# One root for all node tiles, slots made during the key sums, two turning banks, and the tail trip ahead of the cast

## What was changed

Four things are altered.

1. The tables and scratch tiles in `w_adj` get places of their own, so the loads no longer wait for the edge rows to be free. DVE takes the sums of all 25 tiles, ACT makes one root of them, and DVE then scales all tiles; before, each step had its root, and ACT's Sign passes stood behind the fifth.
2. The seven loads of the first layer's weights and biases are issued by ACT at its start, and not by SyncE between the stores and the loads of the tables.
3. `make_slots` is put ahead of DVE's wait for PE's key sums (`k4_used`), and the slots are turned through two PSUM banks in turn, not one.
4. In layer 1 `adjacency_in(b + 1)` (the cast) comes behind tile b's tail trip and not ahead of it.

```diff
-        e_i32 = scratch(TR, 0, 4)[:, 0:TC * B].bitcast(I32)
-        e_f32 = scratch(TR, 8, 4)[:, 0:TC * B]
-        range_t = scratch(NB, 0, 16)
-        t_most = scratch(B, 16, 4)[:, 0:NT]
-        t_min, t_max, t_msk, t_val, t_iot = (range_t[:, NT * i:NT * i + NT] for i in range(5))
+        e_i32 = scratch(TR, 0, TC * B).bitcast(I32)
+        e_f32 = scratch(TR, 1000, TC * B)
+        t_most = scratch(B, 2000, NT)
+        t_msk, t_val, t_min, t_max, t_iot = (scratch(NB, at, NT) for at in (0, 800, 2800, 3600, 4400))
+        bn_all = cut(6400, NB * 6).rearrange("p (b n) -> p b n", n=6)
...
+        slot_ps = ((ps_agg, agg_full, agg_free), (ps_t[1], t_act[1], t_free[1]))
...
             sp.dma_start(tile_max, st_max[:, :]).then_inc(tables_stored, 16)
-            sp.dma_start(wqkvs[:, :, 0:3 * D], wview(a["L0_mix_W_qkv"])).then_inc(l_w0, 16)
...
-            sp.dma_start(b_tmp, row(a["L0_mix_b_out"])).then_inc(l_w0, 16)
-
             sp.wait_ge(tables_stored, 32)
-
-            take(sp, tables_made)
...
             def gather(layer, b, feat, before):
                 if layer == 0 and b + 2 < NB:
                     slots_in(b + 2)
-                if layer == 1 and b + 1 < NB:
-                    adjacency_in(b + 1)
...
                         bass.IndirectOffsetOnAxis(ap=idx_tail[:, 0:1], axis=0)).then_inc(tail_full, 16)
+                if layer == 1 and b + 1 < NB:
+                    adjacency_in(b + 1)
...
                     for i in range(G):
-                        take(pe, agg_free)
+                        ps, full, free = slot_ps[(G * g + i) % 2]
+                        take(pe, free)
...
-                        last.then_inc(agg_full, 1)
+                        last.then_inc(full, 1)
...
-                        take(act, agg_full)
+                        ps, full, free = slot_ps[n % 2]
+                        take(act, full)
                         if n >= 2:
                             act.wait_ge(slot_stored[n % 2], 16 * (n // 2))
-                        chain(act.activation(slot_out[n % 2], ps_agg[:, 0:3 * SL], ACT.Copy))
-                        act.sem_inc(agg_free, 1)
+                        chain(act.activation(slot_out[n % 2], ps[:, 0:3 * SL], ACT.Copy))
+                        act.sem_inc(free, 1)
...
-            with act.Fori(0, NS):
-                root(sd[:, :])
+            act.dma_start(wqkvs[:, :, 0:3 * D], wview(a["L0_mix_W_qkv"])).then_inc(l_w0, 16)
...
+            act.dma_start(b_tmp, row(a["L0_mix_b_out"])).then_inc(l_w0, 16)
+            root(sd_all)
             act.wait_ge(most_loaded, 16)
...
             dve.sem_inc(tables_made, 1)
-            dve.wait_ge(tables_stored, 32)
-            dve.sem_inc(scratch_free, 1)
-            dve.sem_inc(tables_made, 1)
-
             chain.restart()
             for s in range(NS):
                 dve.wait_ge(step_got[s], 16)
-                for i in range(G):
-                    last = dve.bn_stats(bn6[:, i, :], x_big[:, s * G + i, :])
+                for b in range(G * s, G * s + G):
+                    last = dve.bn_stats(bn_all[:, b, :], x_big[:, b, :])
                 chain(last)
...
+            chain(last)
+            chain(ts(sd_all, mv_all[:, :, 1], LN_EPS, None, ALU.add))
+            root()
+            chain(dve.reciprocal(rs_all, sd_all))
+            for s in range(NS):
+                for b in range(G * s, G * s + G):
+                    last = ts(xg[:, b, 0:D], x_big[:, b, :], mv_all[:, b, 0:1], rs_all[:, b:b + 1], ALU.subtract, ALU.mult)
                 chain(last)
                 dve.sem_inc(feat0_full, 1)
...
+                make_slots(CSR.get(s, ()))
                 take(dve, k4_used)
-                make_slots(CSR.get(s, ()))
                 chain.restart()
```

More of the change, by code:

```diff
@@ L261, in scratch @@
         def scratch(rows, at, n):
-            return w_adj[0:rows, 257 * at:257 * (at + n)]
-        e_i32 = scratch(TR, 0, 4)[:, 0:TC * B].bitcast(I32)
-        e_f32 = scratch(TR, 8, 4)[:, 0:TC * B]
-        range_t = scratch(NB, 0, 16)
-        t_most = scratch(B, 16, 4)[:, 0:NT]
-        t_min, t_max, t_msk, t_val, t_iot = (range_t[:, NT * i:NT * i + NT] for i in range(5))
+            return w_adj[0:rows, at:at + n]
+        e_i32 = scratch(TR, 0, TC * B).bitcast(I32)
[3 more added lines that the diff above has]
+        bn_all = cut(6400, NB * 6).rearrange("p (b n) -> p b n", n=6)
+        mv_all = cut(6600, NB * 2).rearrange("p (b n) -> p b n", n=2)
+        sd_all, rs_all = cut(6700, NB), cut(6750, NB)
         l_edge, l_w0, l_wh, l_l1, l_c, l_bc, l_b1 = (
@@ L275, in program @@
         const_full = sem("consts_made")
-        tables_made, tables_stored, tables_loaded, tile_iota, scratch_free, tabs_ready = (
+        tables_made, tables_stored, tables_loaded, tile_iota, tabs_ready = (
             sem(n) for n in ("range_tables_made", "range_tables_stored", "range_tables_loaded", "tile_numbers_made",
-                             "edge_rows_free", "block_tables_ready"))
+                             "block_tables_ready"))
         feat0_full, feat0_stored = sem("feat0_made"), sem("feat0_stored")
@@ L562, in _ @@
                     pool.dma_start(marks[k:k + 1, :], pad_rows[0:1, 0:D]).then_inc(y_landed[layer][i], 16)
-            take(pool, scratch_free)
             pool.iota(t_iot, [[1, NT]], base=0, channel_multiplier=0,
                       allow_small_or_imprecise_dtypes=True).then_inc(tile_iota, 1)
-            take(pool, scratch_free)
             take(pool, first_tiles)
@@ L832, in turn_slots @@
                     for i in range(G):
-                        take(pe, agg_free)
+                        ps, full, free = slot_ps[(G * g + i) % 2]
+                        take(pe, free)
                         for n in range(5):
-                            o = ps_agg[:, SL * min(n, 2):SL * min(n, 2) + SL]
+                            o = ps[:, SL * min(n, 2):SL * min(n, 2) + SL]
                             mm(o, slot_src[:, i, n, SL:3 * SL], ident_b[0:B, 0:SL], n < 3, False)
                             last = mm(o, slot_src[:, i, n, 0:2 * SL], ident_b[0:B, SL:2 * SL], False, n in (0, 1, 4))
-                        last.then_inc(agg_full, 1)
+                        last.then_inc(full, 1)
             def hidden(w):
@@ L1230, in experts @@
                         chain.restart()
-            with act.Fori(0, NS):
-                root(sd[:, :])
+            act.dma_start(wqkvs[:, :, 0:3 * D], wview(a["L0_mix_W_qkv"])).then_inc(l_w0, 16)
+            act.dma_start(wqkvs[:, :, 3 * D:4 * D], wview(a["L0_gnn_W_self"])).then_inc(l_w0, 16)
+            act.dma_start(wo[:, :, :], wview(a["L0_mix_W_out"])).then_inc(l_w0, 16)
+            act.dma_start(b1_col[:, 0:KC], a["L0_mix_b_qkv"][2 * D:3 * D].rearrange("(c p) -> p c", p=128)).then_inc(l_w0, 16)
+            act.dma_start(bias0[:, 0:3 * D], row(a["L0_mix_b_qkv"])).then_inc(l_w0, 16)
+            act.dma_start(bias0[:, 3 * D:], row(a["L0_gnn_bias"])).then_inc(l_w0, 16)
+            act.dma_start(b_tmp, row(a["L0_mix_b_out"])).then_inc(l_w0, 16)
+            root(sd_all)
             act.wait_ge(most_loaded, 16)
@@ L1445, in _ @@
                 dve.wait_ge(step_got[s], 16)
-                for i in range(G):
-                    last = dve.bn_stats(bn6[:, i, :], x_big[:, s * G + i, :])
+                for b in range(G * s, G * s + G):
+                    last = dve.bn_stats(bn_all[:, b, :], x_big[:, b, :])
                 chain(last)
[L1449 to L1457, removed]
+                for b in range(G * s, G * s + G):
+                    last = dve.bn_aggr(mv_all[:, b, :], bn_all[:, b, :])
+            chain(last)
[3 more added lines that the diff above has]
+            for s in range(NS):
+                for b in range(G * s, G * s + G):
+                    last = ts(xg[:, b, 0:D], x_big[:, b, :], mv_all[:, b, 0:1], rs_all[:, b:b + 1], ALU.subtract, ALU.mult)
                 chain(last)
```

## The computation

```python
xn = layernorm(x)
x = x + (xn @ W_self + segment_sum((xn @ W_nb)[src] * w[:, None], dst) + b) \
      + l0_mix(xn)              # q and k squared and normalised, kv = k2.T @ v over all nodes
x = x + l0_ffn(layernorm(x))    # hidden 1024, top-1 of 8 experts
xn = layernorm(x)
h = segment_sum((xn * out_degree**-0.5)[src], dst) * in_degree**-0.5
x = x + elu(h @ W + b) + l1_mix(xn)      # linear attention, feed-forward 1024, two layernorms
x = x + l1_ffn(layernorm(x))    # top-2 of 8 experts of 512
```

## The kernel as it stood

| | |
|---|---|
| time, median of 3 runs | 3253.57 us (3252.06 to 3257.29) |
| profiled execution | 3254.87 us, span 3253.3 us |
| granted TensorE clock, mean of the span | 0.853 of full speed |
| busy PE / weight load / DVE / ACT / GpSimd | 2475.9 / 1974.8 / 1165.7 / 1081.4 / 593.7 us |
| chain that ended last | PE 52%, DMA 20%, unknown 11%, ACT 4%, DVE 4% |
| costliest group | L721 matmuls of `xg` with `w_adj`, x2500, 658.4 us |

### Profiler output for the unedited kernel

How to read it: one execution, slowest core, us unless ns; L and a number is a source line. 1 busy time by engine, 2 the same in 40 slices (tenths; PEclk the granted TensorE clock), 3 DMA queues, 4 the chain that set the end, 5 groups by cost and what they waited for, 6 DMA issues and landing times.

```text
span 3253.3 us, 39165 instructions
## 1 busy us (share of the span) xinstructions
PE 2475.9 (76%) x11905; PEld 1974.8 (61%) x11906; DVE 1165.7 (36%) x2489; ACT 1081.4 (33%) x1985; POOL 593.7 (18%) x482
## 2 busy tenths in 40 slices
PE   0766599989889798864899266787878787944887
PEld 0343588877868677653788144556555565633676
DVE  4333477754544545421000432023232424230111
ACT  2222277756555556511333211021212121112222
POOL 1520011100100101021121000311213121223544
PEclk9877599999898989976899687888878787866999
DMA  3221111110110201033222232312121221043443
GB/s 121 78 73 36 32 41 41 38 59 24 60 37 15 69 29 61 22 110 91 78 65 69 95 124 56 87 40 66 42 65 44 65 53 55 25 104 76 93 82 64
DMA packets 162715, 202.07 MB, mean 62 GB/s; under 512 B 59800, under 2 KB 131119, under 8 KB 162580
## 3 DMA queue, kind: packets, MB, share of 16 engines
q0 software_dynamic: 75168, 89.11, 11.7%
q1 hardware_dynamic: 77312, 102.40, 9.5%
q10 hardware_dynamic: 10100, 8.87, 0.9%
HBM read 108.51 MB, written 93.74 MB: 62 GB/s over the span
## 4 chain that ended last, share of the span: by engine, by line
PE 52%; DMA 20%; another core or an unknown queue 11%; ACT 4%; DVE 4%; SPq 3%; issue 3%; POOL 1%; ACTq 1%; DVEq 0%; POOLq 0%
PE bank L721 48%; DMA agg_rows<-agg_t 15%; PE bank L727 4%; DMA arena<-agg_rows 3%; POOL w_adj L571 1%; SPq L493 1%; ACT arena L1236 1%; ACT t L1126 1%; SPq L397 1%; SPq L486 1%; DMA rows_b<-arena 0%; DMA out_rows<-arena,ids_cur 0%; ACT w_qc L1165 0%; DVE arena L1842 0%
## 5 line engine op out<-in xcount | busy, mean ns | idle before, releaser
L721 PE MATMUL bank<-xg,w_adj 125*125 125x256 f32 (+1 forms) x2500 | 658.4, 402 | 10.8 <-POOLq L72 10.8
L721 PEld LDWEIGHTS bank<-xg,w_adj 125*125 125x125 f32 x2500 | 459.3, 196 | 76.0 <-issue 12.1
L721 PEld LDWEIGHTS bank<-arena,row_hot 128*125 128x125 f32 x3200 | 432.9, 202 | 80.7 <-issue 60.2
L721 PE MATMUL bank<-arena,row_hot 128*125 128x100 f32 x3200 | 439.6, 285 | 41.5 <-remote 19.8
L727 PE MATMUL bank<-ident,arena 125*128 125x125 f32 (+1 forms) x650 | 145.0, 348 | 361.2 <-remote 263.9
L721 PE MATMUL bank<-t,w_h 128*128 128x250 f32 (+1 forms) x1184 | 331.2, 433 | 15.4 <-remote 10.4
L727 PEld LDWEIGHTS bank<-ident,arena 125*128 125x128 f32 (+1 forms) x650 | 88.9, 173 | 414.5 <-issue 409.8
L1164 ACT ACTIVATE w_adj<-bank 125x200 f32<-125x200 f32 x400 | 216.2, 540 | 275.9 <-PE bank L721 267.9
L1523 DVE TENSOR_TENSOR row_hot<-iota_all,arena 128x2000 f32<-128x2000 f32 x100 | 223.8, 2238 | 232.3 <-PE bank L721 226.2
L721 PEld LDWEIGHTS bank<-t,w_h 128*128 128x128 f32 x1184 | 233.3, 202 | 110.4 <-issue 58.6
L721 PE MATMUL bank<-w_adj,arena 128*125 128x256 f32 x1024 | 241.1, 393 | 0.0
(11 more groups left out here) (314 smaller groups left out, 3020.0 us busy)
## 6 DMA issues: line engine op xcount, KB each, us to landing
sorted_in<-pad_rows POOLq DMA_DIRECT2D x16, 878.4 KB, 16.7
arena<-sorted_in SPq DMA_DIRECT2D x49, 251.0 KB
counts<-count_a SPq DMA_DIRECT2D x13, 781.2 KB
count_a<-counts POOLq DMA_DIRECT2D x13, 781.2 KB, 7.8
counts<-w_qc SPq DMA_DIRECT2D x12, 781.2 KB
w_qc<-counts POOLq DMA_DIRECT2D x12, 781.2 KB, 6.3
arena<-rows_b SPq DMA_DIRECT2D x5, 1875.0 KB
w_adj<-in_L_ffn_Wd POOLq DMA_DIRECT2D x8, 1024.0 KB
```

The lines of the kernel that those rows point to most:

```text
L721: return pe.matmul(o, w, r, start=first, stop=last, skip_group_check=not check)
```

## Timing with the edit

New time over old: 0.9759, so faster.

The changed kernel took 3173.79 us (median of four runs, 3172.66 to 3179.7) against 3252.82 us for the kernel before on the same chip: a ratio of 0.9759, 95% interval 0.9742 to 0.9776, or 79 us less. Its profiled execution, 3179.7 us, was 6 us above its median, so the two traces stand 75.2 us apart.

A forecast was written before the change was run, and what follows sets the result against it. The prediction took three stretches to be held by waits, not by PE's work. Opening 22, slots 23, turning 8 and layer 1 17 us sum to 70 us saved: 3184 us, range 3162 to 3212.

The forecast's parts named there:

- The opening: Opening: with DVE taking the sums while node rows land, Sign passes begin some 22 us earlier; term of 22 us.
- The step that failed: Opening: with no weights queued ahead of it, `t_most` should be in about 7 us behind the stored tables, near 41.5.
- this risk: Opening: the 22 us would be less if the weights on ACT's queue slow the node rows; no size given.
- Slots made during the sums: Four attention steps: make_slots needs only the first 4.7 us of PE's sums; 5.7 us saved four times, 23 us.
- A wait of 1.2 us: Attention steps: make_slots would end about 1.2 us after PE's sums, in place of a 6.9 us wait.
- Nothing else of PE's work changes: Whole kernel: beyond the four terms, PE's work stays as it was; no size given.
- Two banks: Slot turning: two banks let PE and ACT overlap, limited by two store buffers; 1.6 us for each of five groups, 8 us.
- Layer 1: Layer 1's sums: edge load no longer behind cast and counts load; 10 us at first tail, 7 over remaining tiles, 17.
- The rival, a cast that comes too late for PE: Layer 1: cast behind edge load and gather loses 3.5 us in each of 24 tiles, 84 us; 3285 us; slower, chance 0.03.

## Review

### Why the prediction was right, and where its terms were off

The kernel became 79 us faster, ratio 0.9759; 70 us were forecast, and the time of 3173.8 us lies in the range of 3162 to 3212 us. The main cause is idle time of PE taken out of the attention steps by one order on DVE: `make_slots` ahead of the wait for PE's key sums, worth 32 of the 79 us. With it alone put back behind that wait, the kernel took 3206.77 us, ratio 0.9856, and the dense stage of layer 0 began 31 us later. The tail trip ahead of the cast is the second cause, and DVE's earlier start in the opening the third. Two terms of the forecast were too small and one too large.

**The opening, forecast 22 us, measured 13.3 us.** The mechanism was right: ACT's Sign passes stood behind a root that DVE asked for only once the tile tables were stored. With that wait and the five roots put back, the passes began at 66.2 us and not at 48.8. The number of roots has no part in it: with five roots and no wait they began at 50.0 us, held by the load of `t_most` (the table of tile maxima that the passes read). The step that failed was that `t_most` would be in near 41.5 us; it came at 48.8. So the passes came 15.2 us sooner, and of these 1.5 us were lost again between the last pass and GpSimd's first gather. The weights' loads had been moved to ACT's queue at time zero, where they ran beside the loads of the node rows. In the stretch from 2.5 to 12 us the DMA engines moved 215 GB/s against 132 GB/s before, but the tables, last on SyncE's queue behind the node rows, were stored at 42.4 us and not at 34.2. With the weights issued behind the tables the passes began at 40.9 us, which shows it. The prediction named this risk in a clause and put no microseconds to it. The Trainium skill, "DMA: Bandwidth & Descriptors", section "Queues, rings and completion order", says that SyncE's and ACT's queues are rings on the same 16 engines, and that each engine takes packets from them in turn. The trace agrees: with both queues full the stores landed 8.2 us later.

**Slots made during the sums, forecast 23 us, measured 32 us.** Up to the first slot the size was right: in the step that the forecast was read from, PE came to it 5.8 us sooner (17.5 us after the sums began before, 11.7 us after the change), four times 5.7 being the forecast. That it fitted so well is partly luck. A wait of 1.2 us was to be left, and none was (7.0 us went); but the sums themselves took 11.7 us and not 10.5, at a granted clock of 0.57 against 0.64. What was missed is what PE's pause did to the matmuls behind it. The granted clock, from the stretches of the two traces, before first:

```profile
194.00:201.00 7.00, 4.40 (x52) 3.26 (x53) 2.57 (x6) 1.66 (x5) 0.00 (x0) 0.50 0.17 56
```

```profile
176.00:199.00 23.00, 20.18 (x80) 9.20 (x76) 7.85 (x15) 9.29 (x39) 0.00 (x0) 1.00 0.12 39
...
218.00:239.00 21.00, 19.36 (x68) 8.78 (x64) 6.47 (x12) 8.00 (x33) 0.00 (x0) 1.00 0.10 30
```

The columns are the stretch, its length, then busy us (instructions) of PE, weight load, DVE, ACT and GpSimd, the granted clock as a share of 2.4 GHz, DMA share and GB/s. Before, after a pause of 6.8 us, PE turned the slots at 0.50, the 1.2 GHz level. Now the slots' end and the projections that follow run at 1.00. The last slot and eight projection matmuls take 3.98 us and not 6.50, and with the wait alone put back they took 6.51 us again. By that order four steps lost 32 us, 25 of them before the first slot and 7 behind it. "Nothing else of PE's work changes" was the sentence that failed: the count is the same, the speed is not. The size of this in one step isn't fixed: in an execution with the same attention code, with only the order in layer 1 changed, PE waited 0.4 and 1.1 us for the first slot in two steps, and the same matmuls took 5.67 and 5.41 us.

**Two banks, forecast 8 us, measured 8.5 us.** With all slots turned through one PSUM bank again, and nothing else altered, the dense stage began 8.5 us later. About 2 us of that are the clock in one step and not the turning, so the turning itself gave a little less than forecast. That the two store buffers limit the gain, as forecast, agrees with the chain, where a store of 1.6 us stands between two copies; it was not tried by itself.

**Layer 1, forecast 17 us, measured 22 to 23 us.** With the cast alone put back ahead of the tail trip, all before it the same within a microsecond, the end came 23.3 us later. The first tail gave 8.9 us (a wait of 14.6 us became 5.75 us), where 10 were forecast; its edge load still stood behind two loads of counts on the same queue and took 9.1 us. The steps behind it gave more than the 7 us put to them: the first six tiles alone gained 18.4 us with the first tail in it. In the following tiles the pitch fell from 15.4 to 13.1 us. The tail's rows are there when PE ends its 50 pieces, where two of five tiles had waited 2.1 and 2.4 us; and the granted clock over this stretch is 0.96 against 0.90. In the trace before, the 50 pieces took 13.16 us behind the wait of 2.1 us and 11.13 us in the tile without one; now they take 11.13 us. So the clock behind a wait was missed here as in the attention steps.

**The rival, a cast that comes too late for PE, did not occur.** The rival was that it would cost 3.5 us in each of 24 tiles. A cast begins behind the gather's issue and takes 2.86 us; in the first tile it was over at 1987.2 us, and PE came to the next tile at 1992.4. The pitch fell by 2.3 us and did not rise by 3.5.

**The sum.** The opening, the attention steps with their slots, and layer 1 came to 13.3 + 40.8 + 22 us, against 22 + 31 + 17. The opening's miss of 9 us and the 9 us by which the slots gained more nearly cancel. That the total was nearer than its parts is luck. In the two traces the dense stage gave back 5.4 us (1135.5 against 1140.9 us). It is unchanged code, and in the eight traces taken it runs from 1129.3 to 1147.2 us, so these 5.4 us are not charged to the change. Another 3.2 us came between the dense stage and layer 1's sums, where no code was changed either.

### What to carry to other kernels

Work that one engine does while TensorE waits for it can cost more than the wait itself: here a wait of 6.9 us in each of four steps cost 32 us in all, and 7 of them were lost behind the waits, where matmuls ran at half the clock. Look for work that is ready early but stands behind a wait it doesn't need (`make_slots`, the tail's edges, the sums of the node tiles), and move that wait. When loads are moved to an idle queue to get them out of the way, ask what else is in flight then: beside the first big load they delayed the small store at its tail by 8 us.

### What the runs showed that was not expected

**ACT stands still for 7 to 13 us at a loop's jump, longest in the two kernels with five unrolled roots.** At the jump back of layer 0's loop ACT's first instruction came 7.8 us after its last one in the changed kernel, 7.1 us in the kernel before, and 13.3 and 13.5 us in the two kernels with five unrolled roots, which are some instructions more at the head of ACT's program. PE's waits for ACT's copies (`count_a`) were 31.2 and 31.1 us in those two over the dense stage, 16.8 to 19.6 us in the six other traces. That is 12 us more waiting than in the changed kernel. Their dense stages were only 6.4 and 2.4 us longer, since PE was busy 5 and 10 us less there, so the waits don't account for all that their times lost (13 and 27 us by the ratios). That the place of the loop in ACT's program is the reason was not tried by itself, and stays an inference. In the stretch of such a wait in the changed kernel (808 to 824 us) a queue for instructions is at work beside a load of 1250 KB:

```profile
q8 instruction: 2, 0.03, 0.8%
```

The Trainium skill, "Runtime: NRT & Kernel Launch", section "Instruction fetch mechanics", says that a taken branch whose target is outside the two pages held must fetch that page before it goes on. The wait of 7.8 us at the jump and the packets on that queue agree with it; no run here separates it from other causes.

**The same matmuls differ by 14 us.** PE's busy time over the dense stage's 5800 matmuls ran from 989.9 to 1003.9 us in the eight traces, at a mean granted clock of 0.89 to 0.91. Single executions of one kernel were up to 15 us apart. A difference of 10 us in total time is therefore better sized by an event close behind the edit.

**Unrolled, the five roots loaded their table once.** In the loop of the kernel before each root had an ACT_TABLE_LOAD of 1.28 us ahead of it; unrolled, only the first did, and a step went from 6.4 to 5.1 us.
